# Feed-forward of a two-sequence transformer layer: rounding, statistics, residuals and the last two tiles reordered

**Profiler page.** One profiled execution on the slowest core, in us unless ns is written; L12 is line 12 of the kernel. 1 busy time (PEld: TensorE's weight loads), 2 busy tenths in 40 slices (PEclk: granted clock), 3 DMA queues, 4 the chain that ended last, 5 costly groups with the idle time before them and its releaser, 6 DMA issues. The chain is left out here.

```text
span 2627.8 us, 46130 instructions; the slowest of 8 cores (2614.6 to 2627.8 us)
## 1 busy us (share of the span) xinstructions
PE 2302.0 (88%) x14634; PEld 1033.6 (39%) x14634; DVE 1848.4 (70%) x2541; ACT 1768.7 (67%) x1828; POOL 617.2 (23%) x555
## 2 busy tenths in 40 slices
PE   5988998888885989999889999999988788999996
PEld 2433443333233434444334444444432343444442
DVE  5578876787787888878846455555546868788882
ACT  2289997888845865565121999999995677556531
POOL 1100002333355012323631000000003601143344
PEclk9999998999987999999989999999999899999997
DMA  8634443453533211212355000000012331122202
GB/s 171 124 119 125 142 145 121 137 173 137 189 136 136 106 42 63 94 53 73 93 166 111 14 18 18 16 16 18 18 49 91 141 130 49 57 72 80 82 33 80
DMA packets 78691, 238.82 MB, mean 91 GB/s; under 512 B 8064, under 2 KB 20480, under 8 KB 78208
## 3 DMA queue, kind: packets, MB, share of 16 engines
q0 software_dynamic: 43776, 126.36, 16.0%
q1 hardware_dynamic: 34688, 109.51, 12.7%
HBM read 210.94 MB, written 42.21 MB: 96 GB/s over the span
## 5 line engine op out<-in xcount | busy, mean ns | idle before, releaser
L801 ACT ACTIVATE s_pt<-psc,s_bnd 128x1024 bf16<-128x1024 f32 x1024 | 1056.3, 1126 | 111.5 <-PE psc L477 105.4
L500 PE MATMUL psa<-s_pt,s_vsb 64*128 64x512 bf16 x4056 | 668.3, 382 | 60.3 <-DVE s_ivfm L700 50.7
L1221 PE MATMUL psc<-s_w2q,s_gact 128*128 128x512 fp8e4 x2048 | 460.9, 385 | 23.4 <-ACT s_fsb L1444 16.4
L477 PE MATMUL psc<-s_qk 64*128 64x512 bf16 x2048 | 409.6, 383 | 27.7 <-ACT s_pt L801 17.8
L1454 ACT ACTIVATE s_gact<-s_hb,cb_sb,cw_sb 128x512 bf16<-128x512 bf16 x256 | 187.5, 803 | 278.7 <-DVE s_hb L1288 278.7
L414 PE MATMUL psb<-s_xn,s_xqfm 64*128 64x512 bf16 x1752 | 350.2, 381 | 25.1 <-DVE s_bnd L664 25.0
L500 PEld LDWEIGHTS psa<-s_pt,s_vsb 64*128 64x128 bf16 x4056 | 188.0, 94 | 340.7 <-issue 310.3
L1499 POOL CAST s_gact<-s_yi 128x1024 bf16<-128x1024 int16 x128 | 183.3, 1459 | 544.6 <-DVE s_yi L1352 544.6
L1221 PEld LDWEIGHTS psc<-s_w2q,s_gact 128*128 128x128 bf16 x2048 | 202.6, 99 | 273.5 <-issue 40.0
L1186 PE MATMUL psa<-s_xqfm,s_w1g 128*128 128x512 bf16 x1024 | 241.6, 388 | 18.1 <-DVE s_sgb L1344 8.8
L1186 PE MATMUL psb<-s_xqfm,s_w1g 128*128 128x512 bf16 x1024 | 234.0, 379 | 7.0 <-DVE s_m L1255 7.0
(11 more groups left out here) (128 smaller groups left out, 2754.0 us busy)
## 6 DMA issues: line engine op xcount, KB each, us to landing
s_wst<-w_t POOLq DMA_DIRECT2D x64, 1024.0 KB, 6.9
s_w1g<-w1q SPq DMA_DIRECT2D x64, 512.0 KB, 3.2
s_wst<-x SPq DMA_DIRECT2D x32, 512.0 KB, 4.2
s_ivfm<-sums SPq DMA_DIRECT2D x128, 128.0 KB, 3.0
s_xb<-x SPq DMA_DIRECT2D x32, 512.0 KB, 4.1
x2scr<-s_xb SPq DMA_DIRECT2D x32, 512.0 KB, 2.7
s_x2b<-x2scr POOLq DMA_DIRECT2D x16, 1024.0 KB, 5.2
out<-s_x2b POOLq DMA_DIRECT2D x32, 512.0 KB, 3.8
```

The lines of the kernel that those rows point to most:

```text
L477: ins = t_.matmul(scp[t % 2][:, h * 512:(h + 1) * 512], kbuf(p)[r, kt * 128:kt * 128 + 128], qbuf(p)[r, qb * 512:qb * 512 + 512], start=Tr ...
L500: ins = t_.matmul(acc[:, h * 512:(h + 1) * 512], v_weights(t, h, rows), exps(t)[rows, h * 512:(h + 1) * 512], start=(kt == 0 and r == 0), ...
L801: a.activation(exps(t), scp[t % 2][:], AF.Exp, bias=small(p, 13)).then_inc(ex)
L1221: ins = t.matmul(fps[:, f0:f0 + 512], gact[:, g0:g0 + 128], w2q[:, c * D + nb * 512:c * D + (nb + 1) * 512], start=(c == 0), stop=(c == HC ...
```

**Timings so far.**

| Of the profiled execution | |
|---|---|
| time; span of the slowest core | 2629.77 us; 2627.8 us |
| spans of the 8 cores | 2614.6 to 2627.8 us |
| busy TensorE, VectorE, ScalarE, GpSimd | 88%, 70%, 67%, 23% of the span |
| DMA | 91 GB/s mean |

**Task.**

```python
x = x + _layernorm(_L0_attn_ref(_layernorm(x), ...))
x = x + _layernorm(_L0_ffn_ref(_layernorm(x), ...))

def act_quant(x):
    scale = 127.0 / jnp.clip(jnp.max(jnp.abs(x), axis=-1, keepdims=True), 1e-05)
    return jnp.clip(jnp.round(x * scale), -128, 127) / scale
def bit_linear(x, w):                      # weights become -1, 0, 1 times one scale
    return jnp.einsum('bsd,hd->bsh', act_quant(x), weight_quant(w))
...
h = bit_linear(x, w1)                      # 1024 -> 4096
h = depthwise_conv1d(h, conv_w, conv_b)    # 3 taps along the tokens
h = jax.nn.silu(h)
return bit_linear(h, w2)                   # 4096 -> 1024
```

**Change tried.** In the feed-forward alone: (1) the items W = 19 to 22 are rounded one period sooner (19 in P = 28, as a second item there), none in P = 32, and the last items are spread as 26 and 27 in P = 36, 28 in 37, 29 and 30 in 38, 31 in 39. (2) For P below 32, the LayerNorm statistics of a pair are put between the two evacuations of a period instead of at its end; the affine step of pair 4 goes into P = 31. (3) In P = 32 the left product is added ahead of the absolute value of the group before. (4) For P above 32, GpSimd adds the residual of a pair ahead of the casts of that period, not behind them. (5) ScalarE's copy of a tile waits for the residual of its own tile only. (6) At the end of the last sequence, the two tiles of the last pair go through statistics, power, affine and normalisation one by one, and VectorE adds their residuals.

```diff
--- before.py
+++ after.py
@@ -1093,9 +1093,14 @@
 
     def rounded_at(P):
 
-        if P < 35:
-            return [P - 10] if P >= 10 else []
-        return [W for W in (2 * P - 45, 2 * P - 44) if W < NW]
+
+        late = {28: [18, 19], 32: [], 33: [23], 34: [24], 35: [25], 36: [26, 27], 37: [28],
+                38: [29, 30], 39: [31]}
+        if P in late:
+            return late[P]
+        if P > 28:
+            return [P - 9] if P < 32 else []
+        return [P - 10] if P >= 10 else []
 
     with contextlib.ExitStack() as es:
         w2q = ctx.place(s, "w2q", [128, HC * D], F8)
@@ -1277,6 +1282,8 @@
                                     hps[h][:].rearrange("p (c t) -> p c t", c=2),
                                     bass.AP(ivfm, b * 512, [[S, 128], [0, 2], [1, 512]]),
                                     ALU.mult).then_inc(evac)
+                    if h == 0 and P >= 15 and P % 4 == 3:
+                        stats((P - 15) // 4)
                 if b == 0:
                     o = hal_ps(g)
                     v.tensor_tensor(bass.AP(hal, 4 * g * 10 + 2,
@@ -1371,6 +1378,39 @@
                 v.wait_ge(stat, 8 * q + 7)
                 v.tensor_scalar_add(vk[:, 2:4], vk[:, 0:2], 1e-5).then_inc(stat)
 
+            def last_stats(j):
+
+                v.wait_ge(cpd, 2 * NQ - 1 + j)
+                if j == 0:
+                    v.wait_ge(ab, 2 * NQ - 2)
+                for nb in range(2):
+                    v.bn_stats(stt[:, j * 12 + nb * 6:j * 12 + nb * 6 + 6],
+                               fsb[:, j * D + nb * 512:j * D + (nb + 1) * 512]).then_inc(stat)
+                n = 8 * (NQ - 1) + 5 * j
+                v.wait_ge(stat, n + 2)
+                v.bn_aggr(mv[:, 2 * j:2 * j + 2], stt[:, j * 12:j * 12 + 12]).then_inc(stat)
+                v.wait_ge(stat, n + 3)
+                v.tensor_tensor(vk[:, j:j + 1], mv[:, 2 * j + 1:2 * j + 2], kcol(3, 1, 2 + j, 1),
+                                ALU.mult).then_inc(stat)
+                v.wait_ge(stat, n + 4)
+                v.tensor_scalar_add(vk[:, 2 + j:3 + j], vk[:, j:j + 1], 1e-5).then_inc(stat)
+
+            def last_affine(j):
+                v.wait_ge(pw, NQ + j)
+                if j == 0:
+                    v.wait_ge(idn, 2 * NQ - 2)
+                v.tensor_tensor(vk[:, 6 + j:7 + j], vk[:, 4 + j:5 + j], kcol(3, 0, 2 + j, 1),
+                                ALU.mult).then_inc(ab)
+                v.wait_ge(ab, 2 * NQ - 1 + 2 * j)
+                v.scalar_tensor_tensor(vk[:, 8 + j:9 + j], mv[:, 2 * j:2 * j + 1], -1.0,
+                                       vk[:, 6 + j:7 + j], ALU.mult, ALU.mult).then_inc(ab)
+
+            def last_residual(j):
+                v.wait_ge(x2_in, 16 * NQ)
+                v.wait_ge(idn, 2 * NQ - 1 + j)
+                v.tensor_tensor(x2b[:, j * D:(j + 1) * D], x2b[:, j * D:(j + 1) * D],
+                                fsb[:, j * D:(j + 1) * D], ALU.add).then_inc(fin)
+
             def affine(q):
                 b, lo = q // 2, 2 * (q % 2)
                 v.wait_ge(pw, q + 1)
@@ -1388,7 +1428,7 @@
                     scale_chain((P - 10) // 8)
                 if P == 34:
                     spread_copy(3)
-                if P >= 16 and P % 4 == 0:
+                if P >= 16 and P % 4 == 0 and P != NP and (P - 16) // 4 < (NQ if after else NQ - 1):
                     affine((P - 16) // 4)
                 if P % 8 == 1 and 17 <= P < NP + 8:
                     absolute(P - 2)
@@ -1399,6 +1439,8 @@
                         quantise(W)
                 if P < NP:
                     evacuate(P)
+                if P == NP - 1:
+                    affine(4)
                 if P == 9:
                     absolute(7)
                     maximum(7)
@@ -1409,9 +1451,11 @@
                     scale_chain(0)
                 if P == 10:
                     spread_copy(0)
+                if P == NP:
+                    add_left(P - 1)
                 if 2 <= P <= NP + 1 and P % 8 != 1:
                     absolute(P - 2)
-                if 1 <= P <= NP:
+                if 1 <= P < NP:
                     add_left(P - 1)
                 if P < NP:
                     left_products(P)
@@ -1422,8 +1466,15 @@
                 if P % 8 == 2 and 10 <= P < NP:
                     for W in rounded_at(P):
                         quantise(W)
-                if P >= 15 and P % 4 == 3 and (P - 15) // 4 < NQ:
+                if P >= NP and P % 4 == 3 and (P - 15) // 4 < (NQ if after else NQ - 1):
                     stats((P - 15) // 4)
+                if not after and P == NP + LAG:
+                    last_stats(0)
+                    last_affine(0)
+                    last_stats(1)
+                    last_residual(0)
+                    last_affine(1)
+                    last_residual(1)
                 if after and P == NP + 6:
                     for i in range(after.early):
                         after.stats(v, i)
@@ -1437,9 +1488,9 @@
         @blk.scalar
         def _(a):
             def copy_f(q):
-                if q >= 1:
-                    a.wait_ge(fin, 2 * q)
                 for j in range(2):
+                    if q >= 1:
+                        a.wait_ge(fin, 2 * q - 1 + j)
                     a.wait_ge(sl, 8 * q + 7 + j)
                     a.activation(fsb[:, j * D:(j + 1) * D], fps[:, j * D:(j + 1) * D],
                                  AF.Copy).then_inc(cpd)
@@ -1468,8 +1519,9 @@
                 a.activation(grp(P), grp(P), AF.Silu).then_inc(silu)
 
             def norm(q):
-                a.wait_ge(ab, 2 * q + 2)
                 for j in range(2):
+                    if j == 0 or not after and q == NQ - 1:
+                        a.wait_ge(ab, 2 * q + 2 + 2 * j if not after and q == NQ - 1 else 2 * q + 2)
                     a.activation(fsb[:, j * D:(j + 1) * D], fsb[:, j * D:(j + 1) * D], AF.Identity,
                                  bias=vk[:, 8 + j:9 + j], scale=vk[:, 6 + j:7 + j]).then_inc(idn)
 
@@ -1511,25 +1563,41 @@
                     g.wait_ge(ab, 2 * q)
                 g.tensor_tensor(vk[:, 4:6], vk[:, 2:4], sb["nhalf"][:], ALU.pow).then_inc(pw)
 
+            def last_rsqrt(j):
+                g.wait_ge(stat, 8 * (NQ - 1) + 5 * j + 5)
+                if j == 0:
+                    g.wait_ge(ab, 2 * NQ - 2)
+                g.tensor_tensor(vk[:, 4 + j:5 + j], vk[:, 2 + j:3 + j], sb["nhalf"][:, 0:1],
+                                ALU.pow).then_inc(pw)
+
             def residual(q):
                 g.wait_ge(x2_in, 16 * (q + 1))
                 for j in range(2):
                     g.wait_ge(idn, 2 * q + j + 1)
                     g.tensor_tensor(x2b[:, j * D:(j + 1) * D], x2b[:, j * D:(j + 1) * D],
                                     fsb[:, j * D:(j + 1) * D], ALU.add).then_inc(fin)
+                store(q)
+
+            def store(q):
                 for j in range(2):
                     g.wait_ge(fin, 2 * q + j + 1)
                     g.dma_start(rows(dr["out"], q, j), x2b[:, j * D:(j + 1) * D]).then_inc(out_st, 16)
 
             for P in range(NP + LAG + 3):
+                if P > NP and P % 4 == 1 and (after or P < NP + LAG + 2):
+                    residual((P - 17) // 4)
                 for W in rounded_at(P):
                     cast(W)
                 if P >= 14 and P % 4 == 2 and (P - 14) // 4 < NQ:
                     load_x2((P - 14) // 4)
-                if P >= 15 and P % 4 == 3 and (P - 15) // 4 < NQ:
+                if P >= 15 and P % 4 == 3 and (P - 15) // 4 < (NQ if after else NQ - 1):
                     rsqrt((P - 15) // 4)
-                if P >= 17 and P % 4 == 1:
+                if 17 <= P < NP and P % 4 == 1:
                     residual((P - 17) // 4)
+                if not after and P == NP + LAG:
+                    last_rsqrt(0)
+                    last_rsqrt(1)
+                    store(NQ - 1)
                 if after and P == NP + 4:
                     after.early_loads(g)
                     for name, sem_ in ctx.sems.items():
```

**Estimate beforehand.** TensorE was taken to bound the middle, a VectorE and GpSimd chain the drains, a bare chain the end. Savings of 15.4, 16.4 and 3.8 us, together 35.6 of 2629.77, gave 2594, with friction 2597 us; range 2578 to 2645.

**Effect.** Run time went down by 1.1%.

After the change the kernel took 2603.68 us (median of 4 runs, 2601.47 to 2886.39); before it, over the 4 runs that are now there, 2658.73 us (2632.05 to 2862.41). The ratio is 0.9889 with a 95% interval of 0.986 to 0.9918, about 1.1% less. Some executions ran with half of the chip at a lower granted clock, which lifts the medians of before, so the ratio leaves them out, and where only such a profile was there (the first experiment) its undisturbed cores 4 to 7 are read.

What follows compares the result with a forecast made beforehand.

Steps and rivals of the forecast that it cites:

- the maximum: Drain: statistics and rounding taken out of P = 31 to 32 bring it some 8 us sooner, removing TensorE's 2.35 us wait.
- The sum for the two drains and the end: Both drains and the run's end: savings of 15.4, 16.4 and 3.8 us, together 35.6 us.
- the end: After TensorE's last matmul: last pair's tiles one by one with VectorE's additions, 8.5 us instead of 12.3, 3.8 us less.
- that of sequence 0: Sequence 0's drain: 3.0 + 2.35 + 9.03 + 2 = 16.4 us saved, if the next attention starts sooner by as much.
- the middle: Middle of a feed-forward, TensorE-bound: moved statistics fill idle VectorE time; gain nothing, at best a microsecond or two.
- the drains: End of each feed-forward, bound by a VectorE and GpSimd chain: 15.4 us saved in sequence 1, 16.4 in sequence 0.
- residuals ahead of casts free the copy: Drain: copy free about 8 us before TensorE needs it, removing waits of 7.33 us (sequence 1) and 9.03 us (sequence 0).
- the wait for item 22: Drain: TensorE's 3.00 us wait for this item's cast, removed by having the item a period sooner.
- if the next attention starts sooner by as much: After sequence 0's drain: condition on its 16.4 us saving, that the following attention starts sooner by the same time.
- The way to the other side: Drains: pair-buffer traffic or P = 28's extra item stalls TensorE, late evacuations add 2 to 3 us; about 2640 us.
- Its first half: Each drain: stores and loads of x2 through the single pair buffer stall TensorE for as long as was won.

Runs made afterwards that it cites:

- the first experiment: Residual additions put back behind the casts on GpSimd for P above 32, against the kernel after the change; ratio 0.9832 to the kernel before, drains 85.9 us.

**Why the prediction was right in its direction and wrong in its sizes.**

**What the change did.** The kernel became 1.1% faster (ratio 0.9889, 0.986 to 0.9918) because TensorE's last second product comes sooner in the two drains, by 14.5 and 13.65 us, and because the span ends 4.9 us sooner behind it. In the drain of sequence 1 TensorE's waits fell from 13.1 us (3.00 for a cast, 2.35 for the maximum, 0.38 for another cast, 7.33 for a copy) to the 3.31 us for the maximum; most of the rest of that gain is matmuls that ran slower behind these waits. In the next attention's entry 7.5 us of the first drain's gain were lost again. The other stretches moved by 1 to 2 us each, those of untouched code too.

**The forecast against it.** 2597 us was forecast and 2603.68 us measured, inside the range of 2578 to 2645. But the gain was too large. The sum for the two drains and the end, 35.6 us, was taken off the profiled execution's 2629.77 us; the spans fell by 27.95 us (median of the cores). The term that failed most is that of sequence 0, 16.4 us: 14.5 us came in its drain, 7.5 us were lost at the next attention's entry, and 7.0 us are left. And the prediction did not say how 2629.77 us stood to the median of 2685.25 us that was known then: beside that median, 2597 us reads as a gain of 3.3%, which no term of the sum held, and 1.1% was measured. A forecast has to name the time that it is taken from and give the gain as a ratio to it.

**Right: the middle.** The hidden products, where TensorE is the bound, were given "at best a microsecond or two" and gained 1.8 and 1.1 us. That the statistics between two evacuations fill idle time of VectorE fits this, but no run put them back, and untouched code moved by as much.

**Right in time, wrong in cause: the drains.** 15.4 us (sequence 1) and 16.4 us (sequence 0) were forecast, 13.65 and 14.5 us came. The step that failed is "residuals ahead of casts free the copy": beside the new list of rounded items they are not needed for it, and they cost time. With only the residuals put back behind the casts the drains got shorter still, 85.9 us instead of 90.6 and 90.45 us, and the kernel's ratio fell to 0.9832 (0.9809 to 0.9856): beside the new list this part of the change costs 4.6 us per drain. The copy was free either way; its wait came back, 4.2 us, only when the list of rounded items was put back as well. Beside the old list the residuals ahead of the casts do free the copy: with only the list put back the drains took 93.3 and 93.9 us, with both put back 96.9 and 95.4 us. Added one after another, the parts make this: drains of 105.1 and 104.1 us before; 96.9 and 95.4 us with statistics, affine step, left product and the copy's wait changed; 85.9 us with the list of items as well; 90.6 and 90.45 us with the residuals ahead of the casts on top. In sequence 1 TensorE's waits go along with it: 13.1, 8.5, 1.6 and 3.3 us. So of the 13.65 us there, 8.7 belong to the first step, whose parts were not measured one by one, 9.5 to the list, and the residuals take 4.55 back. That the totals came so near the forecast is in part luck: the wait for the maximum was counted as gone and stayed, and the slow matmuls behind the wait for item 22, 16 in 5.30 us where 16 take 3.62 us at the full clock, went with it and had not been counted.

**Wrong: the maximum.** With statistics and rounding moved away it was to come "some 8 us sooner" and TensorE's wait of 2.35 us for it to go. The wait was 3.31 us. From the start of the last hidden product to the end of the folding it took 24.6 us before and 20.7 us after (slowest cores), and 16.8 us with the residuals put back behind the casts (core 5). So 7.7 us were there to be won, near the forecast, and the residuals took half of it back. The residual of pair 4, now ahead of that period's cast, runs at the same time as the folding of the maximum: the two folding steps took 2.65 and 2.57 us beside it, and 0.69 us each with the residual behind them. On five of the eight cores the 16 matmuls behind the wait then took 5.9 to 6.0 instead of 3.62 us in sequence 1; on the slowest core the granted clock was 0.63 over that stretch instead of 1.00. A GpSimd addition with two inputs was counted for its own time and place in the list only, not for what it does to VectorE. The Trainium skill, "SBUF — State Buffer", section "Who interferes with whom", says that a VectorE instruction with two SBUF inputs and a GpSimd instruction that reads SBUF use a shared port, and that whichever comes second is blocked until the other ends. The trace agrees: a step of 0.69 us that starts 1.02 us into the residual takes 2.65 us, some 2 us longer, and the residual's two additions take 5.87 instead of 4.64 us.

**Wrong: the entry.** The 16.4 us of sequence 0 stood under the condition "if the next attention starts sooner by as much", and it did not. TensorE was ready 14.5 us sooner, but GpSimd's chain through the buffer that holds one pair had moved much less: residual of pair 6, its store, the load of x2 for pair 7, residual of pair 7, and only behind it the power for the attention's fifth tile. The residual of pair 6 began 14.9 us ahead of TensorE's last second product before, 6.8 us after. On all eight cores the power for the fifth tile began 14.0 us behind the start of that product before and 19.2 to 23.1 us after, and the entry went from 93.3 or 93.4 us to 100.2 to 103.9. With both the residuals and the list of items put back the power was at 14.0 us again and the entry at 93.3. With just the load of x2 moved behind the power of pair 7 the first wait fell from 10.20 to 6.03 us, but a second one of 8.52 us came, and the entry stayed at 101.1 us. With the four tile statistics of the next attention put on VectorE behind the affine step of pair 6, and their powers on GpSimd behind its residual, this residual came 10.8 us ahead on the slowest core, the power at 15.3 to 18.6 us, the entry fell from 100.85 to 95.65 us and the ratio to 0.9847 (0.9808 to 0.9887). So the chain is shown as the cause of most of the loss; the 2.3 us that remain above the 93.35 us of before were not traced. Within the chain, the stores of pair 6 landed later too, 7.7 to 9.1 us behind their issue after the change, 4.3 to 7.4 us before it and 3.7 to 4.5 us in the run just told, while loads of x tiles for the attention ran beside them. Short stores alone are not enough: with those statistics put on VectorE just one period later the stores landed in 3.7 to 4.4 us as well, but the residual of pair 6 started later still, 4.0 us ahead on the slowest core, and the entry stayed at 101.65 us. How much of the 7.5 us is the stores and how much the residual's late start, no run separates.

**Nearly right: the end.** From TensorE's last matmul to the last residual 8.5 us were estimated in place of 12.3, and 8.3 us came: 4.0 us less, where 3.8 were forecast. The whole end stretch gained 4.9 us; the rest lies behind the residual and was not traced. The mechanism was the forecast one: a VectorE addition of 1.23 us per tile in place of GpSimd's 2.3 us, and one tile's chain beside the other's.

**The way to the other side**, some 2640 us if stores and loads of x2 through the one pair buffer or the extra rounded item stalled TensorE in each drain, did not come about as a whole. Its first half did in part: the pair buffer stalled TensorE, at the next attention's entry and not in the drain.

**What to carry to other kernels.**

When a bound engine is ready sooner, follow the other engines' lists on to the next stage and ask which chain did not move along; what is gained in a drain is kept only if the next stage's first inputs move as well. Before an instruction on GpSimd is put ahead, look at what VectorE does at that moment: here two-input work on both at once cost 4.6 us per drain where the better place in the list had nothing left to win. And undo the parts of a bundle one by one and together: here the part that looked like the cause cost time, the same part helped beside the old list, and list and residuals together won nothing in sequence 0, where the next stage took their gain (drain and entry 191.45 us with them, 190.2 without).

**What the hardware showed that was not expected.**

- Two folding steps of VectorE took 2.65 and 2.57 us beside a GpSimd addition, 0.69 us each without it; the addition itself stretched from 4.64 to 5.87 us for its two halves. With the residuals back behind the casts, VectorE steps of only 4 columns ran beside the addition and took 2.40 and 2.19 us instead of 0.22 and 0.16 us.
- A wait of TensorE of 3.31 us was followed by 16 matmuls that took 5.95 us instead of 3.62 us, the granted clock of that stretch being 0.63 instead of 1.00: the slower clock cost 2.3 us on top of the wait. On three of the eight cores the same wait (3.29 to 3.30 us) was followed by 16 matmuls in 3.62 us.
- GpSimd's idle time ahead of the load for pair 7 in sequence 0, held by the stores of pair 6, was 9.29 us after the change, 4.83 us before it, and 2.16 us where the residual came sooner. The stores' own time from issue to landing was 8.5, 4.5 and 3.8 us on these cores.
